# A pipelined retention layer with a mixture of experts: scores moved to the front of a step, wo and W2 moved behind the first norm's transposes, even sums in another PSUM bank

### What does this kernel compute?

```python
# x: (2, 2048, 128) f32 = 4096 tokens, 32 chunks of 128
xn = layernorm(x)
# branch A: four layers of retention (H = 8 heads of 16) and a gelu block
for i in range(4):
    h = layer_norm(X) * ln_scale + ln_bias
    Q, K, V = rotate(h @ Wq[i]), rotate(h @ Wk[i]), h @ Wv[i]
    att = einsum('bnhd,bmhd->bhnm', Q, K) * decay_matrix      # causal, decays by head
    Y = group_norm(att @ V) * gn_scale[i] + gn_bias[i]
    Yr = (swish(h @ Wg[i]) * Y) @ Wo[i] + X                   # "wo"
    X = gelu((layer_norm(Yr) * ln_scale + ln_bias) @ W1[i]) @ W2[i] + Yr
# branch B: top-1 of 8 experts with a capacity of 641 rows, on xn
out = x + X_after_4_layers + moe(xn)
```

### Which lines change?

On TensorE the scores go from behind the first norm's transposes to right behind the variances; wo and W2 go from the front of the step to between the transposes t1 and V; tq and tk go ahead of w1b and of the spread of the deviations (`spread`). On ScalarE the second half of the gelu goes behind qT and kT. On VectorE two of the four score multiplies go ahead of wo's addition and two behind the second norm's statistics. The banks change with it: wo and w2 take banks 4 and 1, p0 takes bank 3, and the even sums take y's bank 3 in all steps but the first.

```diff
--- before.py
+++ after.py
@@ -245,15 +245,18 @@
             sems(n, GC) for n in ("scores_psum", "probs_ready", "qkv_psum", "qkv_read", "qk_ready"))
         merged, summed, slot_ready = (sem(n) for n in ("merged", "summed", "slot_ready"))
 
+        ALWAYS, EARLY, LATE = range(-1, STEPS + 3), range(-1, 0), range(0, STEPS + 3)
         BANK_USES = [
-            ("var", 1, -1, vare_ready), ("wo", 7, -2, attn_added), ("w2", 4, -3, ffn_added), ("t1", 0, 1, xT_ready),
-            ("s0", 2, 0, probs_ready[0]), ("s1", 5, 0, probs_ready[1]), ("s2", 6, 0, probs_ready[2]),
-            ("s3", 7, 0, probs_ready[3]), ("v", 0, 1, v_ready), ("p0", 1, 1, qkv_read[0]), ("p1", 2, 1, qkv_read[1]),
-            ("g", 5, 1, gate_ready), ("p2", 6, 1, qkv_read[2]), ("p3", 7, 1, qkv_read[3]), ("t2", 0, -2, x2T_ready),
-            ("w1a", 1, -2, ha_ready), ("w1b", 5, -2, hb_ready), ("rt", 7, -1, z1_ready), ("tq", 2, 1, q_ready),
-            ("tk", 0, 1, kT_ready), ("kv0", 6, 1, kv_read), ("kv1", 4, 1, kv_read),
+            ("var", 1, -1, vare_ready, ALWAYS), ("s0", 2, 0, probs_ready[0], ALWAYS), ("s1", 5, 0, probs_ready[1], ALWAYS),
+            ("s2", 6, 0, probs_ready[2], ALWAYS), ("s3", 7, 0, probs_ready[3], ALWAYS), ("t1", 0, 1, xT_ready, ALWAYS),
+            ("wo", 4, -2, attn_added, ALWAYS), ("w2", 1, -3, ffn_added, ALWAYS), ("v", 0, 1, v_ready, ALWAYS),
+            ("p0", 3, 1, qkv_read[0], ALWAYS), ("p1", 2, 1, qkv_read[1], ALWAYS), ("g", 5, 1, gate_ready, ALWAYS),
+            ("p2", 6, 1, qkv_read[2], ALWAYS), ("p3", 7, 1, qkv_read[3], ALWAYS), ("t2", 0, -2, x2T_ready, ALWAYS),
+            ("y", 3, 0, y_ready, ALWAYS), ("w1a", 1, -2, ha_ready, ALWAYS), ("tq", 2, 1, q_ready, ALWAYS),
+            ("tk", 0, 1, kT_ready, ALWAYS), ("w1b", 5, -2, hb_ready, ALWAYS), ("rt", 7, -1, z1_ready, ALWAYS),
+            ("kv0 early", 6, 1, kv_read, EARLY), ("kv0", 3, 1, kv_read, LATE), ("kv1", 4, 1, kv_read, ALWAYS),
         ]
-        PLACE = {name: i for i, (name, _, _, _) in enumerate(BANK_USES)}
+        PLACE = {use[0]: i for i, use in enumerate(BANK_USES)}
 
         def place(name):
             return bank[BANK_USES[PLACE[name]][1]]
@@ -265,11 +268,14 @@
             while t >= -1:
                 while k > 0:
                     k -= 1
-                    _, bk, off, s = BANK_USES[k]
-                    if bk == b and 0 <= t + off < STEPS:
+                    _, bk, off, s, steps = BANK_USES[k]
+                    if bk == b and t in steps and 0 <= t + off < STEPS:
                         return s, t + off + 1
                 t, k = t - 1, len(BANK_USES)
             return None
+
+        def even_sums(t):
+            return "kv0 early" if t in EARLY else "kv0"
 
         def counts(t):
             return lambda k: t + k + 1
@@ -411,6 +417,8 @@
             def gate_rows(g):
 
                 pe.wait_ge(ln0_odd if g % 2 else ln0_even, g // 2 + 1)
+                if g == GC:
+                    pe.wait_ge(qkv_read[0], 1)
                 if g == GC + 1:
                     pe.wait_ge(v_ready, 1)
                 for j in range(GC):
@@ -480,7 +488,7 @@
 
             def experts():
 
-                for b in (0, 1, 2, 4, 5, 6, 7):
+                for b in range(8):
                     pe.wait_ge(*last_use(b, 0, EXPERTS_AT))
                 pe.wait_ge(y_ready, EXPERTS_AT)
                 run_experts(expert)
@@ -497,6 +505,8 @@
             def project(t, j):
 
                 free(f"p{j}", t)
+                if t == 0 and j == 0:
+                    pe.wait_ge(g_slots, 1)
                 mm(place(f"p{j}")[:, 0:2 * P], xT[:, cols(j)],
                    row(wqkv_all, layer_of(t + 1))[:, :, 0:2 * P]).then_inc(qkv_psum[j], 1)
 
@@ -531,11 +541,11 @@
                                          start=False, stop=False, tile_position=(32 * r, 32 * r), skip_group_check=True)
                 return last
 
-            def sums(a):
+            def sums(t, a):
 
                 for j in range(GC):
                     for r in range(4):
-                        last = pe.matmul(place(f"kv{a}")[cols(r, 32), cols(j, 32)],
+                        last = pe.matmul(place("kv1" if a else even_sums(t))[cols(r, 32), cols(j, 32)],
                                          qk[halves[a], j, P + 32 * r:P + 32 * r + 32],
                                          vtok[halves[a], j, cols(r, 32)],
                                          start=True, stop=True, tile_position=(HP * a, 32 * r))
@@ -567,6 +577,18 @@
                             last = pe.matmul(place("var")[cols(q, 32), cols(j, H)], ysq[:, cols(4 * j + q, 32)], blockmean,
                                              start=True, stop=True, tile_position=(0, 32 * q))
                     last.then_inc(var_psum, 1)
+                if sa:
+                    pe.wait_ge(kT_ready, n(0))
+                    pe.wait_ge(q_ready, n(0))
+                    for r in range(4):
+                        free(f"s{r}", t)
+                    scores()
+                if sp_:
+                    free("t1", t)
+                    pe.wait_ge(xhat_ready, n(1))
+                    transposes("t1", lambda j: xhat[:, j, :], t1_psum)
+                if t == -1:
+                    gating(2, 3)
                 if sf:
                     free("wo", t)
                     pe.wait_ge(zT_ready, n(-2))
@@ -584,18 +606,6 @@
                         for k in range(2):
                             last = mm(place("w2")[:, cols(j)], hT[:, k, cols(j)], wl[:, :, cols(k)], k == 0, k == 1)
                     last.then_inc(w2_psum, 1)
-                if sp_:
-                    free("t1", t)
-                    pe.wait_ge(xhat_ready, n(1))
-                    transposes("t1", lambda j: xhat[:, j, :], t1_psum)
-                if t == -1:
-                    gating(2, 3)
-                if sa:
-                    pe.wait_ge(kT_ready, n(0))
-                    pe.wait_ge(q_ready, n(0))
-                    for r in range(4):
-                        free(f"s{r}", t)
-                    scores()
                 if sp_:
                     if t == -1:
                         pe.wait_ge(v_centred, 1)
@@ -625,7 +635,7 @@
                     pe.wait_ge(x2hat_ready, n(-2))
                     transposes("t2", lambda j: xhat2[:, j, :], t2_psum)
                 if sa:
-                    need(pe, y_ready, n(-1))
+                    free("y", t)
                     pe.wait_ge(vpair_ready, n(0))
                     pe.wait_ge(probs_ready[3], n(0))
                     values(par).then_inc(av_done, 1)
@@ -635,10 +645,6 @@
                     free("w1a", t)
                     pe.wait_ge(x2T_ready, n(-2))
                     mm(place("w1a")[:, :], w1_all[:, layer_of(t - 2), 0:P], x2T[:, :]).then_inc(w1a_psum, 1)
-                    free("w1b", t)
-                    mm(place("w1b")[:, :], w1_all[:, layer_of(t - 2), P:2 * P], x2T[:, :]).then_inc(w1b_psum, 1)
-                if sg and t < STEPS:
-                    spread(t, n)
                 if sp_:
                     for j in range(GC):
                         pe.wait_ge(qk_ready[j], n(1))
@@ -646,11 +652,17 @@
                     transposes("tq", lambda j: qk[:, j, 0:P], tq_psum)
                     free("tk", t)
                     transposes("tk", lambda j: qk[:, j, P:2 * P], tk_psum)
-                    free("kv0", t)
+                if sf:
+                    free("w1b", t)
+                    mm(place("w1b")[:, :], w1_all[:, layer_of(t - 2), P:2 * P], x2T[:, :]).then_inc(w1b_psum, 1)
+                if sg and t < STEPS:
+                    spread(t, n)
+                if sp_:
+                    free(even_sums(t), t)
                     pe.wait_ge(v_ready, n(1))
-                    sums(0)
+                    sums(t, 0)
                     free("kv1", t)
-                    sums(1).then_inc(kv_psum, 1)
+                    sums(t, 1).then_inc(kv_psum, 1)
 
             run_steps(step, experts)
 
@@ -777,8 +789,6 @@
                     act.wait_ge(w1a_psum, n(-2))
                     need(act, w2_psum, n(-3))
                     act.activation(hT[:, 0, :], place("w1a")[:, :], ACT.Gelu_apprx_tanh).then_inc(ha_ready, 1)
-                    act.wait_ge(w1b_psum, n(-2))
-                    act.activation(hT[:, 1, :], place("w1b")[:, :], ACT.Gelu_apprx_tanh).then_inc(hb_ready, 1)
                 if sp_:
                     act.wait_ge(tq_psum, n(1))
                     need(act, inter_done, n(0))
@@ -789,6 +799,9 @@
                         last = act.activation(kT[:, :, m, :], place("tk")[:, :].rearrange("p (i n) -> p i n", n=HP),
                                               ACT.Copy, scale=cst[:, HEADMASK + m:HEADMASK + m + 1])
                     last.then_inc(kT_ready, 1)
+                if sf:
+                    act.wait_ge(w1b_psum, n(-2))
+                    act.activation(hT[:, 1, :], place("w1b")[:, :], ACT.Gelu_apprx_tanh).then_inc(hb_ready, 1)
                 if t + 2 < STEPS:
```

(11 more changed lines are left out.)

### What does the profiler show before the change?

How to read it: one execution, slowest core, us unless ns; L and a number is a source line. 1 busy time by engine, 2 the same in 40 slices (tenths; PEclk the granted TensorE clock), 3 DMA queues, 4 the chain that set the end, 5 groups by cost and what they waited for, 6 DMA issues and landing times.

```text
span 691.9 us, 33030 instructions
## 1 busy us (share of the span) xinstructions
PE 621.6 (90%) x14236; PEld 505.8 (73%) x14236; DVE 478.1 (69%) x1562; ACT 422.4 (61%) x861; POOL 436.5 (63%) x424
## 2 busy tenths in 40 slices
PE   1787899869999889999999999999999999999764
PEld 1666678747878777787788787888888887878642
DVE  6596889911112278788788887888888888987532
ACT  4545677733342276676677777777776777777322
POOL 5357777701010288788788788787887787886440
PEclk9978999979999999999999999999999999999878
DMA  9931000023342100000000000000000000000001
GB/s 298 370 109 31 18 19 18 19 72 101 118 130 69 39 12 11 11 12 11 8 8 7 8 8 8 7 8 12 7 8 8 7 7 23 23 22 26 23 20 31
DMA packets 26849, 30.22 MB, mean 44 GB/s; under 512 B 3016, under 2 KB 21456, under 8 KB 26448
## 3 DMA queue, kind: packets, MB, share of 16 engines
q1 hardware_dynamic: 23344, 21.28, 9.9%
q0 software_dynamic: 3072, 6.82, 3.3%
q10 hardware_dynamic: 288, 0.01, 0.0%
HBM read 18.65 MB, written 9.45 MB: 41 GB/s over the span
## 4 chain that ended last, share of the span: by engine, by line
PE 47%; POOL 9%; issue 6%; DVE 3%; ACT 1%; POOLq 0%; DMA 0%; DVEq 0%; ACTq 0%
PE bank L405 26%; PE bank L400 7%; POOL rstd L1065 5%; PE bank L511 4%; PE bank L530 4%; PE bank L520 3%; PE bank L538 2%; POOL rs L1065 2%; POOL rows_now L1109 1%; PE bank L567 1%; ACT xhat L694 1%; POOL qk L1135 1%; DVE stats L840 1%; DVE rc L809 1%; DVE rs_ L809 0%
## 5 line engine op out<-in xcount | busy, mean ns | idle before, releaser
L1065 POOL TENSOR_TENSOR rstd<-vare,power 128x16 f32<-128x16 f32 x64 | 186.8, 2919 | 38.7 <-DVE vare L993 34.3
L694 ACT ACTIVATE xhat<-res,nmr,rs 128x128 f32<-128x128 f32 x256 | 105.2, 485 | 16.6 <-POOL nmr L1082 16.6
L1065 POOL TENSOR_TENSOR rs<-ve,power 128x4 f32<-128x4 f32 (+1 forms) x68 | 72.6, 1068 | 58.9 <-DVE ve L849 49.9
L405 PE MATMUL bank<-wqkv_all,xT 128*128 128x256 f32 (+1 forms) x512 | 103.5, 347 | 1.6 <-issue 1.6
L809 DVE TENSOR_TENSOR probs<-bank,cst 128x512 f32<-128x512 f32 x128 | 79.5, 683 | 26.3 <-PE bank L511 26.1
L405 PEld LDWEIGHTS bank<-wqkv_all,xT 128*128 128x128 f32 x512 | 79.1, 202 | 23.9 <-issue 18.0
L1135 POOL TENSOR_TENSOR qk<-rc,rs_ 128x256 f32<-128x256 f32 x104 | 73.9, 731 | 15.4 <-DVE rs_ L809 15.3
L405 PE MATMUL bank<-x2T,w_all 128*128 128x512 f32 x128 | 67.3, 651 | 4.3 <-issue 2.4
L405 PE MATMUL bank<-w_all,hT 128*128 128x128 f32 x512 | 62.8, 276 | 0.8 <-ACT hT L781 0.8
L405 PEld LDWEIGHTS bank<-w_all,hT 128*128 128x128 f32 x512 | 60.2, 193 | 2.1 <-issue 2.1
L1119 POOL DMA_DIRECT2D slot_y<-e_room x8 | 7.2, 902 | 86.2 <-DVE e_room L809 86.2
(11 more groups left out here) (105 smaller groups left out, 1272.0 us busy)
## 6 DMA issues: line engine op xcount, KB each, us to landing
e_room<-in_ew SPq DMA_DIRECT2D x16, 256.0 KB, 3.3
slot_x<-e_hT SPq DMA_DIRECT2D x8, 320.5 KB
e_room<-slot_x SPq DMA_DIRECT2D x8, 320.0 KB
slot_y<-e_room POOLq DMA_DIRECT2D x8, 320.0 KB, 4.4
xin<-in_x SPq DMA_DIRECT2D x4, 512.0 KB, 6.4
out<-xin SPq DMA_DIRECT2D x8, 256.0 KB, 2.5
ropec<-in_rope_c SPq DMA_DIRECT2D x2, 512.0 KB, 8.5
ropes<-in_rope_s SPq DMA_DIRECT2D x2, 512.0 KB, 9.3
```

Of the source, the lines that this page charges most:

```text
L405: return pe.matmul(dst, lhsT, rhs, start=start, stop=stop)
L694: last = act.activation(row(dst, j), row(x, j), ACT.Identity, bias=nmr[:, j:j + 1], scale=rs[:, j:j + 1])
L1065: return nc.gpsimd.tensor_tensor(out, v, power[:, 0:v.shape[1]], ALU.pow)
```

### How long did it take before?

| | |
|---|---|
| time, median of 3 | 693.34 us (691.66 to 694.36) |
| profiled execution: its own time, its span | 693.74 us, 691.9 us |
| TensorE matmuls (PE) busy | 621.6 us, 90% |
| TensorE weight loads (PEld) busy | 505.8 us, 73% |
| VectorE (DVE) busy | 478.1 us, 69% |
| ScalarE (ACT) busy | 422.4 us, 61% |
| GpSimd (POOL) busy | 436.5 us, 63% |
| GpSimd roots of the head variances (rstd) | 64 of 2919 ns |
| GpSimd roots of the norms' variances (rs) | 68 of 1068 ns |
| GpSimd sums for Q and K (qk) | 104 of 731 ns |
| waits of PE for ACT's xhat (over the span) | 20.2 us, 12 times |

### What did the forecast say?

The prediction took TensorE to bound the steady steps, busy 39.52 of 40 us. New stalls of 0.7 us per step over about 28 full steps added 20 us, giving 713 us, range 698 to 728.

### Did it help?

New time over old: 1.119, so slower.

The changed kernel takes 775.2 us (median of 4, 773.5 to 779.0) against 693.4 us: a ratio of 1.119, interval 1.114 to 1.124. The profiled execution has a span of 777.2 us. The forecast was slower, 713 us with a range to 728; the direction held, but the loss is 82 us and not 20.

What follows compares the result with a forecast made beforehand.

Steps and rivals of the forecast that it cites:

- matmuls that are only reordered: On TensorE in the steady steps: no matmul is removed, so the change can win only idle time, of which almost none exists.
- wo's addition comes later: On VectorE, behind the gating multiply's delay, two score multiplies and the scan: the addition about 2.7 us later against TensorE.
- 0.7, 0.9 and 0.68: Slack in us absorbing the delay: GpSimd's first reciprocal root, ScalarE's wait for V, x2hat rows ending before TensorE transposes them.
- The second norm makes TensorE wait: New stall of 0.4 to 0.7 us a step at the x2hat transposes, up to 0.4 more at Q and K's.
- The end of the step costs nothing by itself: Transposes of Q and K ahead of the spread: gating multiply about 0.9 us later, counted only within wo's later addition.
- 0.7 us a step over 28 steps: Total new stall on TensorE from the second norm and the Q and K transposes, over about 28 full steps: +20 us.

### Why the prediction had the direction right and the size wrong

- **Main cause.** The change puts the small matmuls of the sums, variances and scores (64, 32 and 128 records in the profile, 448 instructions with their weight loads, in 2.9 us) into one run, and TensorE runs out of instructions: it stood idle in the scores for 26.7 us with no semaphore to wait for, against 2.8 us before. With the scores made of half as many, wider matmuls that idle fell to 0.9 us and the time from 775.2 to 738.4 us, while the same edit made the kernel before 3.3 us slower. With the end of the step put back in both, the kernels with narrow and with wide scores were 33 us apart. So some 33 to 40 us of the 82 are instruction supply. In the trace the 30 unexplained waits of 0.3 us and more stand whole numbers of 256 TensorE instructions apart, to within two, and each ends 1.2 to 1.6 us after a packet of the instruction queue, whose packets hold 256 instructions. Putting 1.4 us of long matmuls (w1b and the spread) into the run cut the idle to 8.9 us and the time by 16 us. This is the step of the prediction that failed: it took matmuls that are only reordered as free on TensorE, looked for a loss only where a chain through the other engines has little slack, and put the supply of instructions at nothing without a reason.
- **Its idle also cost clock.** After the stall at 384.6 us the granted clock of 385.5 to 388.7 was 0.50 (1.2 in place of 2.4 GHz), and the eight records of wo took 1.67 us, against 1.06 us in an undisturbed step. Between 250 and 700 us the changed kernel has ten stretches at 0.50, 37.5 us together, and nine of them begin within 2 us of the end of such a stall in or right behind the scores; the kernel before has one of 3.4 us between 250 and 640 us, and the changed kernel with wide scores one of 3.4 us up to 680 us. That is 34 us more at half clock than before. By an estimate from this length at most half of it, 17 us, was lost, and it is part of the 35 us that TensorE is busy longer with the same matmuls. The windows view of the changed kernel:

```profile
385.50:388.70 3.20, 3.15 (x62) 3.03 (x63) 1.29 (x2) 0.78 (x1) 2.52 (x1) 0.50 0.02 5
389.00:402.00 13.00, 12.23 (x240) 9.40 (x239) 9.62 (x35) 9.14 (x19) 8.31 (x11) 1.00 0.02 4
```

- **wo's addition comes later: right, for another reason, and mis-sized.** The prediction had it 2.7 us later against TensorE, because two score multiplies and a delayed gating multiply stand ahead of it on VectorE, and it took some 2.3 us off as hidden (0.7, 0.9 and 0.68). The addition is 2.26 us later (3.82 us after the variances begin, where it was 1.56), but in the trace it waits for wo's matmuls themselves, which stand behind the scores and t1: the multiplies are done 0.24 us before. With wo and its addition alone moved ahead of the scores again the kernel with wide scores fell from 738.4 to 714.8 us, 24 us. So this place, TensorE's and VectorE's together, is the second cause.
- **The second norm makes TensorE wait: right, about as large as said.** The prediction had 0.4 to 0.7 us at the transposes and up to 0.4 us at those of Q and K. With the instruction stalls gone the waits are 0.31 and 0.46 us a step. But the undisturbed step grew from 15.42 to 17.32 us (the mean of 20 successive ones from 15.9 to 17.5). Most of the other 1.1 us is TensorE itself: 0.42 us of the wide scores, 0.42 us of slower sums and variances (0.98 + 0.64 us against 0.76 + 0.44; why is open) and 0.17 us of W1 cut in two (1.13 + 1.02 us against 1.98). The prediction had counted new idle alone.
- **The end of the step costs nothing by itself: wrong.** The prediction had the gating multiply 0.9 us late and hid it. With the end of the step alone changed in the kernel before, the time was 709.5 us, 16 us more: wo waits 0.47 us a step for the gate product, 13.6 us in all. The multiply was late as said; the reader that is close behind it is wo, not the norm. On top of the rest of the change it is worth 8 us (wide scores) to 12.5 us (narrow ones).
- **The sum.** From the kernel before: the end of the step 16 us, wide scores 3 us, W2's place, the banks and the rest about 2 us (714.8 less 693.4, 16.3 and 3.3), wo behind the scores 24 us, narrow scores in place of wide 37 us: 82 us. The 2 us are what is left over and not a measurement, and the first term was measured without the others; put back last, the end of the step gave 8 to 12.5 us. The forecast of 0.7 us a step over 28 steps, 20 us, was the right sort of term for the other 42 us (16, 2 and 24) and half of them.

### What carries over to other kernels?

Before small matmuls of different uses are placed side by side, count their instructions, weight loads included, over the time they take: a run of 448 in 2.9 us stalled here where 192 in 1.2 us followed by 2.8 us of long matmuls mostly did not. It doesn't stall every time: of the changed kernel's blocks of 256 instructions, 28 were run through in under 2.5 us, and 22 of these ended in such a stall, against 8 of the 84 slower ones. Long matmuls that have to be done anyway, put between the runs, give the queue time, and fewer, wider matmuls are a cheap test of the cause. When a producer is moved, follow what it feeds once around the step: a stage whose result comes back to TensorE with 0.7 us to spare can't take a 1.6 us block of scores ahead of it.

### What did the runs show of the hardware that was not expected?

- "issue" idle in the middle of a group with no wait can be the instruction queue. The signs are stalls that stand whole numbers of 256 instructions apart, and a packet of the queue that ends shortly before TensorE goes on. In the stall of 2.11 us at 476.99 the queue moved one block; the DMA view of 476 to 480 us has

```profile
q8 instruction: 1, 0.02, 2.0%
```

  which is 2.0% of 16 engines over 4 us, so 1.28 us for one packet. At the run's 448 instructions in 2.9 us a block lasts about 1.7 us, little more than that. The queue doesn't run ahead: at 109 of the 113 ends of blocks in the changed kernel exactly as many packets had ended as blocks when TensorE went on, and at the other four one more.
- A matmul of 32 rows and 128 columns of weights that replaces two of 64 columns took 279 ns in the mean against 237 to 240 ns, and all scores of a step 2.01 us against 1.59: half the instructions, a quarter more time.
- The sums took 0.95 us or more in 16 of the 32 steps of the changed kernel and in 24 with wide scores, in place of 0.76, at full clock too; with the end of the step put back it was 3 steps at most. Why stays open.
